# A recommendation tower's first table loads: four tables through ScalarE's DMA queue, the rest behind waits on earlier landings

**Profiler page.** How to read it: one execution, slowest core, us unless ns; L and a number is a source line. 1 busy time by engine, 2 the same in 40 slices (tenths; PEclk the granted TensorE clock), 3 DMA queues, 4 the chain that set the end, 5 groups by cost and what they waited for, 6 DMA issues and landing times.

```text
span 412.9 us, 14002 instructions
## 1 busy us (share of the span) xinstructions
PE 368.3 (89%) x6241; PEld 336.2 (81%) x6241; DVE 228.1 (55%) x311; ACT 178.4 (43%) x512; POOL 271.1 (66%) x288
## 2 busy tenths in 40 slices
PE   0847867886999999999999999999999999988896
PEld 0846766785899989999899989998999989876786
DVE  3856765484736684658556774668466763221220
ACT  2316532344235453546253723454354625653332
POOL 5777777777777777777777777777777777500000
PEclk9995998798999999999999999999999999999669
DMA  7759944332333332432335233333253222100000
GB/s 192 186 138 240 265 106 117 79 85 65 81 89 80 84 80 71 110 86 71 81 90 106 71 81 84 86 82 91 67 104 88 72 53 61 46 3 2 2 2 1
DMA packets 24571, 36.08 MB, mean 87 GB/s; under 512 B 6908, under 2 KB 18300, under 8 KB 24512
## 3 DMA queue, kind: packets, MB, share of 16 engines
q1 hardware_dynamic: 15552, 16.82, 17.7%
q0 software_dynamic: 8960, 18.37, 17.2%
HBM read 35.16 MB, written 0.01 MB: 85 GB/s over the span
## 4 chain that ended last, share of the span: by engine, by line
PE 68%; POOL 19%; issue 6%; ACT 3%; DMA 2%; DVE 1%
POOL rows_in L407 19%; PE pick_ps L446 13%; PE pick_ps L448 12%; PE mlp_ps L511 10%; PE gram_ps L465 8%; PE turn_ps L429 7%; PE mlp_ps L522 7%; PE mlp_ps L507 4%; PE mlp_ps L492 3%; PE mlp_ps L480 3%; ACT pairs_row L565 2%; PE mlp_ps L533 2%; DMA rows_in<-tbl,ids_sb 1%; DMA ids_sb<-ids 1%; ACT vecs L698 1%
## 5 line engine op out<-in xcount | busy, mean ns | idle before, releaser
L407 POOL DMA_INDIRECT rows_in<-tbl,ids_sb x280 | 270.3, 965 | 86.9 <-issue 82.6
L593 DVE TENSOR_TENSOR hots<-id_rows,row_of 125x1024 fp32r<-125x1024 int32 (+1 forms) x149 | 172.6, 1173 | 110.7 <-PE pick_ps L448 106.2
L446 PE MATMUL pick_ps<-hots,tab_hi 125*128 125x256 f32 x570 | 168.6, 325 | 17.8 <-DVE hots L593 17.5
L448 PE MATMUL pick_ps<-hots,tab_lo 125*128 125x256 f32 x570 | 150.3, 292 | 0.0
L446 PEld LDWEIGHTS pick_ps<-hots,tab_hi 125*128 125x128 f32 x570 | 114.3, 201 | 20.8 <-issue 18.7
L448 PEld LDWEIGHTS pick_ps<-hots,tab_lo 125*128 125x128 f32 x570 | 114.7, 201 | 0.9
L698 ACT COPY vecs<-turn_ps 128x128 f32<-128x128 f32 (+3 forms) x154 | 64.3, 510 | 58.6 <-PE turn_ps L429 58.2
L429 PE MATMUL turn_ps<-ident,rows_in 128*128 128x128 f32 x296 | 51.8, 295 | 18.3 <-DMA rows_in<-tbl,ids_sb 13.2
L465 PEld LDWEIGHTS gram_ps<-vecs 128*26 128x26 f32 x4096 | 44.1, 104 | 12.0 <-issue 2.6
L465 PE MATMUL gram_ps<-vecs 128*26 128x26 f32 x4096 | 52.6, 192 | 1.4 <-ACT vecs L711 1.1
L429 PEld LDWEIGHTS turn_ps<-ident,rows_in 128*128 128x128 f32 x296 | 33.4, 146 | 22.1 <-DMA rows_in<-tbl,ids_sb 14.7
(11 more groups left out here) (34 smaller groups left out, 155.2 us busy)
## 6 DMA issues: line engine op xcount, KB each, us to landing
id_rows<-id_columns SPq DMA_DIRECT2D x31, 256.0 KB
rows_in<-tbl,ids_sb POOLq DMA_INDIRECT x280
vecs<-tbl SPq DMA_DIRECT2D x3, 448.0 KB
rows_in<-dense SPq DMA_DIRECT2D x16, 64.0 KB
id_rows<-id_columns SPq DMA_DIRECT2D x6, 128.0 KB
w_pairs<-W_top SPq DMA_DIRECT2D x3, 234.0 KB
w_pairs<-tbl SPq DMA_DIRECT2D x1, 560.0 KB
hidden<-tbl SPq DMA_DIRECT2D x1, 560.0 KB
```

Of the source, the lines that this page charges most:

```text
L407: nc.gpsimd.indirect_dma_start(rows_in[:, k % E_RING, i, :], None, tables[f], bass.IndirectOffsetOnAxis(ap=ids_sb[:, t * F + f:t * F + f + ...
L446: nc.tensor.matmul(out, tab_hi[0:KR, chunk_at[i] + c, :], hots[0:KR, a % HOT_RING, k, :], start=(c == 0), stop=False)
L448: mm = nc.tensor.matmul(out, tab_lo[0:KR, chunk_at[i] + c, :], hots[0:KR, a % HOT_RING, k, :], start=False, stop=(c == chunks[i] - 1))
L593: nc.vector.tensor_tensor(hots[0:KR, a % HOT_RING, 0:w, :], id_rows[0:KR, u % ID_RING, at:at + WIDE].unsqueeze(1).to_broadcast([KR, w, WIDE]),
```

**Starting point.**

- median of 3 runs: 412.88 us (412.19 to 414.85)
- profiled execution, its own time: 414.79 us
- its span: 412.9 us
- mean granted TensorE clock: 0.954 of full speed
- TensorE matmul busy: 368.3 us (89%)
- VectorE busy: 228.1 us (55%)
- ScalarE busy: 178.4 us (43%)
- GpSimd busy: 271.1 us (66%)
- SyncE's and GpSimd's DMA queues: 16.82 MB and 18.37 MB

**Computes.**

```python
# ids (2048, 26); 26 tables of width 128; r_dense_features (2048, 128)
e = jnp.stack([tbl_f[ids[:, f]] for f in range(26)], axis=1)     # (2048, 26, 128)
sd = jnp.einsum('bfd,bd->bf', e, r_dense_features)
ss = jnp.einsum('bfd,bgd->bfg', e, e)
iu, ju = jnp.triu_indices(26, k=1)
z = jnp.concatenate([r_dense_features, sd, ss[:, iu, ju]], axis=1)
h = jnp.concatenate([z, r_dense_features], axis=1)
h = jnp.maximum(h @ W_top1 + b_top1, 0.0)     # W_top1 (607, 512)
h = jnp.maximum(h @ W_top2 + b_top2, 0.0)     # W_top2 (512, 256)
y = h @ W_top3
```

**Patch.** Tables 0 to 3 are issued by ScalarE, at the head of its program and before its first rounding. SyncE's queue now has the ids, the broadcast ids of units 0 and 1 and the first dense tile, then tables 4 to 7, each once the table two before it has landed; the later tables keep their wait on the room's last subtraction.

```diff
+ACT_LOADS = 4
...
+        def load_table(eng, i):
+            rows = tables[HOT[i]].rearrange("(p c) d -> p (c d)", c=chunks[i])
+            eng.dma_start(stage[i][0:KR_A, :], rows[0:KR_A, :]).then_inc(table_landed[i], 16)
+            eng.dma_start(stage[i][KR_A:KR, :], rows[KR_A:KR, :]).then_inc(table_landed[i], 16)
...
-            def load_table(i):
+            load_ids(0)
+            load_dense(0)
+            load_ids(1)
+            for i in range(ACT_LOADS, HOT_TABLES[1]):
+                sp.wait_ge(table_landed[i - 2], 32)
+                load_table(sp, i)
+                if i == ACT_LOADS:
+                    load_ids(2)
+                if i == ACT_LOADS + 1:
+                    load_dense(1)
+            load_ids(3)
+            for i in range(HOT_TABLES[1], NH):
                 if room_of[i] in room_of[:i]:
                     sp.wait_ge(table_lo, max(k for k in range(i) if room_of[k] == room_of[i]) + 1)
-                rows = tables[HOT[i]].rearrange("(p c) d -> p (c d)", c=chunks[i])
-                sp.dma_start(stage[i][0:KR_A, :], rows[0:KR_A, :]).then_inc(table_landed[i], 16)
-                sp.dma_start(stage[i][KR_A:KR, :], rows[KR_A:KR, :]).then_inc(table_landed[i], 16)
-
-            load_table(0)
-            load_ids(0)
-            load_table(1)
-            load_dense(0)
-            load_table(2)
-            load_ids(1)
-            load_table(3)
-            load_ids(2)
-            load_table(4)
-            load_table(5)
-            load_dense(1)
-            load_table(6)
-            load_table(7)
-            load_ids(3)
-            for i in range(8, NH):
-                load_table(i)
+                load_table(sp, i)
             load_ids(4)
...
+            for i in range(ACT_LOADS):
+                load_table(nc.scalar, i)
             high_half(0, 0)
             high_half(1, 0)
```

**Estimate beforehand.** The prediction took the end as the gather landing at about 98 us plus 315 us of TensorE work. It summed 412.9 + 0.5 (ids) - 0.4 (stretching) = 413.0 us, no change, range 410.6 to 415.4 us.

**After the run.** Run time went up by 1.2%.

| | before | after |
|---|---|---|
| median (8 runs each, side by side) | 413.5 us | 417.94 us |
| ratio after to before, 95% interval | | 1.0117 [1.0077, 1.0157] |
| profiled execution, its span | 412.9 us | 414.4 us |
| first gather starts | 3.51 us | 5.45 us |
| last gather starts | 357.88 us | 361.55 us |

The kernel is slower by 1.2%, about 4.8 us. The chip has a slower state, and all ratios leave out executions in it (of before those of 419.44 and 421.04 us; the other six have a median of 413.06 us), but two profiles caught it, those of the kernel with its first gather held and of the changed kernel again, and they are read only up to TensorE's last transposes. The line on the gathers beyond 0.944 us adds up how much longer than 0.944 us, the usual duration, the gathers took; it goes over those that start up to 130 us (97 before, 94 after).

A forecast was written before the change was run, and what follows sets the result against it.

The forecast's parts named there:

- what sets the end: TensorE's end: the gather landing at about 98 us plus 315 us of work; anything TensorE gains earlier is waited off.
- its lead at 60 us: TensorE at the start, freed of waits for low halves: 4 to 8 us ahead by 60 us, off the end-setting path.
- its first pick would be some 2 us earlier: TensorE's first picks at the start: some 2 us earlier, with waits removed and loads on two queues.
- the term for the ids: GpSimd's start: ids share the transfer engines with tables and land 0 to 1.5 us later; 0.5 in the sum.
- the term for the stretching: Gathers beside VectorE's subtractions: about 6 us lost, new alignments moving that about 1.5 us either way; -0.4 in the sum.
- the strongest way to slower: Gather stream: ids 1.5 us later, nearly every subtraction stretching its gather by 1.2 us, 4 us more; 418.5 us.

The follow-up runs named there:

- changed, both edits: Changed kernel with ScalarE's table loads held until the ids landed and the nine subtractions' second operand from PSUM; 0.9861 of the kernel before.

**Why the prediction was wrong.**

**The cause of the loss.** The changed kernel took 417.9 us, 1.0117 of the kernel before. GpSimd fetches the rows with 280 gathers back to back, and at the start TensorE runs dry waiting for them, for the last time at 98.36 us before and at 115.78 us after; from 120 to 355 us it is busy without a break in both. The change made this stream late in two ways. First, ScalarE now starts loading tables at 0.74 us, beside the load of the ids, which landed after 4.4 us instead of 2.5; the first gather began at 5.45 us instead of 3.51. Second, VectorE now gets tables 4 to 6 early and runs its subtractions in a tight rhythm (the seventh at 29.79 us instead of 36.68); in the profiles they stretched the gathers by 7.6 us in all instead of 5.8. Together that is 3.7 us (the last gather started at 361.55 instead of 357.88 us), and TensorE's first transpose of tile 4 came 4.06 us later.

**What shows it.** With ScalarE's table loads held back in the changed kernel until the ids had landed, the first gather was back at 3.46 us and the ratio fell from 1.0117 to 1.0047, though TensorE's first pick then came at 16.6 us. With the kernel before and only the first gather held back (to 6.63 us) the ratio was 1.0055. With the subtractions reading row numbers in PSUM in place of their second operand, so that they stretch no gather (and the output is no longer the reference's), the changed kernel stood at 0.9915 and the kernel before at 0.9881; with the tables held as well the changed kernel stood at 0.9861. With both out of the way nothing remains that the runs can see.

How the 1.2% divides is open. Undoing the early loads gave back 0.7%; but with no stretching the two kernels stood only 0.3% apart, which would leave 0.9% to the stretching; the traces have them about even, 1.94 and 1.80 us. Each ratio is known only to 0.4% or so, too little to choose.

TensorE's last transposes (366.14 us before) moved with the last gather, to within 0.3 us in every kernel, and how late they are gives each kernel's time by itself:

| kernel | last transposes, against before | 1 + that / 413 us | measured ratio, 95% interval |
|---|---|---|---|
| changed | 3.65 us later | 1.0088 | 1.0117 [1.0077, 1.0157] |
| changed, again | 4.69 us later | 1.0114 | 1.0116 [1.0054, 1.0178] |
| changed, ScalarE's loads held until the ids landed | 1.98 us later | 1.0048 | 1.0047 [1.0010, 1.0085] |
| before, first gather held | 1.97 us later | 1.0048 | 1.0055 [1.0017, 1.0093] |
| changed, no stretching | 3.00 us earlier | 0.9927 | 0.9915 [0.9881, 0.9950] |
| before, no stretching | 5.40 us earlier | 0.9869 | 0.9881 [0.9846, 0.9915] |
| changed, both edits | 5.52 us earlier | 0.9866 | 0.9861 [0.9808, 0.9914] |

All seven agree with their intervals. So a difference of TensorE's clock behind that point isn't needed to explain any of them; the profiled executions of before and after had 0.954 and 0.955 of full speed on average.

**Right in the main: what sets the end.** I said that the end is the last gather that TensorE waits for plus a fixed stretch of its work, and that whatever TensorE gains earlier it waits off there. It did get ahead in the changed kernel: its third group of transposes ran at 27.66 us instead of 35.07. Then it stood still for 7.69 us, until a gather had landed. But the gather that gates it last is not a fixed one: I had the one that TensorE waits for at 98 us with 315 us of work behind it, and in the changed kernel the last wait ended at 115.78 us, with 299 us behind it. The 4 to 8 us that I gave TensorE as its lead at 60 us weren't there: its eighth group ran at 52.84 us instead of 48.94. I was also wrong that its first pick would be some 2 us earlier; it came at 11.89 us instead of 10.47, since ScalarE issued eight loads and then loaded its function table (6.90 us) before it rounded table 0. That cost nothing that can be seen: with its first pick at 16.6 us the kernel was faster still.

**Wrong: the term for the ids.** I gave the later landing of the ids 0 to 1.5 us and put 0.5 into the sum. It was 1.94 us in the first profile, and 2.7 and 3.1 us in two later profiles with the same early tables (first gathers at 6.25 and 6.60 us, the ids landing after 5.2 and 5.6 us). The trace of before gave a better bound: the ids, 208 KB, took 2.5 us, and a table of 500 KB would now be issued in the same moment and a second one some 1 us later. By my estimate, an even share with another load doubles the 2.5 us rather than adding a fraction of it. The Trainium skill, "DMA: Bandwidth & Descriptors", section "Issuing engines are not separate DMA queues", says that loads started by different engines run on the same 16 DMA engines and interleave; the 2.5 us that became 4.4 agree, and with the tables held back it was 2.4 again.

**Wrong: the term for the stretching.** I took 1.5 us either way, as if the alignments were chance, and put -0.4 into the sum. They aren't chance while VectorE doesn't wait, as in the changed kernel from 16.2 to 31 us. A subtraction and two comparisons take 3.40 us; two gathers, one of them stretched by 0.90 us, take 0.30 + 1.84 + 0.30 + 0.94 = 3.38 us. A gather that is held back ends 0.8 us after the subtraction in every case, so the next but one starts again 0.18 us behind the next subtraction, and is again stretched by 0.90. In the kernel before VectorE waited up to 3.7 us for roundings, the phases differed and several hits were small (0.27, 0.36, 0.49, 0.55 us). The same rhythm stands in the kernel with ScalarE's tables held (subtractions at 24.32, 27.72 and 31.12 us), where the stretching was 7.8 us. That the rhythm, and not the alignments by themselves, is the cause was read from the traces; no run broke it alone. One reading of mine was also loose: 270.3 less 263 us is 7, not 6; an undisturbed gather takes 0.944 us, 280 of them 264.3, and from there it is 6.

**The range.** Both mis-sized terms had the same sign, 1.9 and 1.8 us where 0.5 and -0.4 stood. My sentence on the slower side had just these two, at their extremes, and came to 418.5 us; I held it for the strongest way to slower and left its time outside the range.

**What to carry to other kernels.**

When the first link of the chain is a small load, ask what else is in flight while it travels: a second queue gives no second path, and a large load that starts beside it delays it about as much as an equal share costs (here 2.5 us became 4.4 to 5.6). Hold large loads until the small one has landed. And where one engine's operations hold up another's, an engine freed of its waits can hold up more, not less: look whether the two rhythms lock.

**What the runs showed of the hardware.**

A VectorE subtraction with both operands in SBUF holds up a GpSimd gather that starts during it: 1.84 us instead of 0.94, the gather ending 0.8 us after the subtraction; a gather that started before it isn't touched (one that started 0.02 us ahead took 0.94 us). The same subtraction with its second operand in PSUM, one number per partition repeated, takes the same 1.21 us and stretches nothing: the 280 gathers fell from 272.0 to 264.5 us in the changed kernel, and its time by 2.0%. The Trainium skill, "GPSIMD Engine Reference", section "Specifications", says that GpSimd shares its SBUF interfaces with VectorE and contends with its instructions that have two SBUF inputs; both numbers agree. The one other addition or subtraction with both operands in SBUF, a sum of two weight tiles, does the same in the kernel before, and the gather again ends 0.8 us after it:

```profile
90.10 0.68 DVE L632 TENSOR_TENSOR w_dense<-w_dense,hidden 128x512 f32<-128x512 f32 x1
...
90.48 1.12 POOL L407 DMA_INDIRECT rows_in<-tbl,ids_sb  x1 [0.30 <-issue]
```

With the nine subtractions edited, this sum still stretched its gather in the kernel before (1.04 us instead of 0.94).
